# Third attention stage: the value product of a step in two visits of both key halves instead of four visits of one

## The chip, the cores and the metric

The kernel runs on one core of one Trainium2 chip. The metric is the device time of one execution in microseconds; lower is better. The engines that matter are TensorE (PE in the profile; its weight loads have a line of their own, PEld), VectorE (DVE), ScalarE (ACT) and the DMA queue that SyncE (SP) issues.

## What is computed

Four transformer blocks with cross-attention run one after the other on `x` (8 sequences, 256 tokens, 512 features), with a context of the same size. All is float32. The third is the one that is changed: grouped attention with 32 query heads and 8 key/value heads of 16 features, then a residual and a layer norm.

```
q = hidden @ Wq + bq;  k = ctx @ Wk + bk;  v = ctx @ Wv + bv
q -> (b, 8 kv heads, 4 groups, 256, 16);  k, v -> (b, 8 kv heads, 256, 16)
scores = einsum('bkgld,bksd->bkgls', q, k) * 0.25 + mask
attn = softmax(scores, -1)
out = einsum('bkgls,bksd->bkgld', attn, v)      # the "value product"
x = out @ Wo + bo + hidden;  y = layer_norm(x) * gamma + beta
```

The first block (attention with 16 heads and an MLP), the second (one head) and the fourth (16 heads) are not changed, though the first and the fourth are built by the same function `attention_phase`, with `GQA` false.

## The kernel before

Each engine has a program of its own, written out by hand, and they meet through semaphores. `attention_phase` walks over "bodies" v = 0 to 9. Body v does the projections and scores of sequence v (the front), the softmax tail, value product and part of the output of sequence v-1 (the back), and the last output product of sequence v-2. So v = 0 has only a front, v = 1 a front and a back, v = 2 to 7 all three (a hardware loop runs five of them), v = 8 no front, v = 9 only the output.

In the third stage a body has four steps g (STEPS), each of eight heads (HS), and a step has four pairs of heads p (NPAIR = 4). TT = 2: 256 queries or keys are two tiles of 128. For each pair TensorE issues, in this order (the function `body` under `block.tensor`):

- one seventh of the projection of this step's queries (and keys at g = 0), L793, one to four matmuls;
- a visit to the value product, `head_outputs`, L813: four matmuls, one for each of four column groups of 32 (`ps[32*j:32*j+32]`). Pair p works on group w = p // 2 of four heads and on the half of the keys kt = p % 2. Each of these float32 matmuls shows in the trace as two records, so a visit is "x8". All four accumulate in the bank B_OT;
- eight transposes of the exponentials `Pb` of another step into two banks, L843 (four for kt = 0, four for kt = 1), which ACT (L490) and DVE (L607) then copy to `PTb`;
- at g = 0, p = 0 the transposes of y, L752;
- another seventh of the projection, L793, except at p = 3;
- the score matmuls of the pair, L872: two for each tile t, four in all, into the banks B_A + t. The first pair of matmuls of tile t waits until DVE has emptied that bank of the pair before (`dve_max`);
- at g = 1 and 2 a quarter of the output product, and at g = 3 a quarter of the V projection, L761, three matmuls.

After the four pairs TensorE turns the step's value product back, L911: it waits for `act_ot`, ACT's copy L485 of the bank B_OT. At g = 3 it first turns the next x (L752), which waits for `dve_e`, the last DVE operation on the projection (L678), then does the rest of V (L761, waits for DVE L663), then L911.

ACT's order within a pair is: at p = 3 first the projection's high part (L527, at g = 0 also L526) and the copy L485, which waits for `pe_pv`; then the copy L490 of the transposes; then four exponentials (L502), which wait for `dve_max`. DVE's order is: the copy L607, at p = 3 the projection's low part (L678, which waits for ACT's L527), then four passes L625 that add the mask and find the maximum, about 0.35 us each, `dve_max` being raised after each two. At g = 2 a copy of the mask (L618) stands before the first L625.

The bank for tile t of the scores is one and the same for all pairs, and the value product of a step reads `PTb` that was filled in the step before, all of it complete before the first visit.

Of the kernel before, what the change touches and what calls it, by code (L numbers as in the profile page):

```python
# [26 lines left out]
S = 256  # L27
TT = S // P
# [8 lines left out]
def wait(eng, sem, value):  # L37

    if isinstance(value, int) and value <= 0:
        return  # L40
    eng.wait_ge(sem, value)
# [92 lines left out]
def attention_phase(nc, c, A, L):  # L134
# [9 lines left out]
    HS, HD, GQA = L["heads"] // STEPS, L["hd"], L["gqa"]  # L144
    NPAIR = HS // 2
# [8 lines left out]
    ps, ident = c["ps"], c["ident"]  # L154
    B_QK, B_OT, B_A, B_PT = 0, 3, 4, 6
# [4 lines left out]
    with ExitStack() as ctx:  # L160
# [16 lines left out]
        if GQA:  # L177
            qst = al.sb("qst", [KROWS, STEPS, HS, S], F32R)
            kst = al.sb("kst", [KROWS, STEPS, 2, S], F32R)
            V = al.sb("V", [P, TT, NK // HD, 32])  # L180
            mask_next, maskN = al.sb("mask_next", [P, TT, S]), al.sb("maskN", [P, TT, S])
        else:
            st = al.sb("st", [P, STEPS, HS, 2, S], F32R)
            V = al.sb("V", [P, TT, D])
        Pb = al.sb("Pb", [P, TT, HS, S])
        PTb = al.sb("PTb", [P, 2, TT, HS, S])
# [57 lines left out]
        def ahead(v, u, of=len):  # L244

            return u * of(items(LOOP)) + count(LOOP, of) if v == LOOP else count(v, of)

        def item_no(v, u, key):
            return ahead(v, u) + items(v).index(key)
# [25 lines left out]
        def back_step(vf, vb, g, lag):  # L275

            b, gg = (vf, g - lag) if g >= lag else (vb, g - lag + STEPS)
            return None if b is None else (b, gg)

        def unit(b, g, i):  # L280

            return b * (STEPS * UNITS) + (g * UNITS + i)
# [445 lines left out]
        def _(pe):  # L728
# [12 lines left out]
            def bank_free(v, u, key):  # L741

                wait(pe, sem["dve_T"], before_in_bank(v, u, key))

            def turn(v, u, kind, src, n=None):

                for t in range(TT):
                    if n is not None:
                        ready(kind, n, t)
                    bank_free(v, u, (kind, t))  # L750
                    for k in range(KC):
                        last = nc.tensor.transpose(ps[:, T_BANK[kind, t], k * P:(k + 1) * P], src[:, t, k * P:(k + 1) * P], ident[:])  # L752
                    last.then_inc(sem["pe_T"], 1)
# [30 lines left out]
            def qk_product(g, part, of):  # L784

                operands = [(0, wq, xT, g * P)]
                if not GQA or g == 0:
                    operands.append((S, wk, cT, 0 if GQA else g * P))
                n = NM * len(operands)
                for m in range(part * n // of, (part + 1) * n // of):  # L790
                    (col0, w, aT, n0), i = operands[m // NM], m % NM
                    (a, h), k = PAIRS[i // KC], i % KC
                    last = nc.tensor.matmul(ps[:, B_QK, col0:col0 + S], w[:, a, k, n0:n0 + P], aT[:, h, k, :],  # L793
                                            start=(i == 0), stop=(i == NM - 1))
                if part == of - 1:
                    last.then_inc(sem["pe_qk"], 1)

            def head_outputs(v, u, vb, g, p):

                if p == 0:  # L800
                    if g == 0:

                        pe.wait_ge(sem["dve_T"], ahead(v, u) - 2 if nxt(v - 1) else ahead(v, u))
                    pe.wait_ge(sem["act_pt"], (vb * STEPS + g) * NPAIR + NPAIR)
                    pe.wait_ge(sem["dve_pt"], (vb * STEPS + g) * NPAIR + NPAIR)
                    wait(pe, sem["act_ot"], vb * STEPS + g)
                w, kt = p // TT, p % TT
                for j in range(4):
                    if GQA:
                        lhsT = V[:, kt, 2 * g + w, :]  # L810
                    else:
                        lhsT = V[:, kt, (4 * g + j) * HD:(4 * g + j + 1) * HD]
                    last = nc.tensor.matmul(ps[32 * j:32 * j + 32, B_OT, w * S:(w + 1) * S], lhsT,  # L813
                                            PTb[:, g % 2, kt, 4 * w + j, :], start=(kt == 0), stop=(kt == TT - 1))
                if p == NPAIR - 1:
                    last.then_inc(sem["pe_pv"], 1)

            def body(v, vf, vb, vo, u):
                F, B, O, N = front(v), back(v), outp(v), nxt(v)
                for g in range(STEPS):  # L820
                    if F:
                        if g == 0:

                            pe.wait_ge(sem["dve_T"], ahead(v, u) - (2 if v else 0))
                        wait(pe, sem["dve_e"], vf * STEPS + g)

                    sa = back_step(vf, vb, g, 2)
                    sp_ = back_step(vf, vb, g, 3)
                    for p in range(NPAIR):
                        if F:  # L830
                            qk_product(g, 2 * p, 2 * NPAIR - 1)
                        if B:
                            head_outputs(v, u, vb, g, p)
                        if sp_ is not None:

                            b, gg = sp_
                            for kt in range(TT):
                                pe.wait_ge(sem["act_exp"], unit(b, gg, 2 * p + 2))

                                wait(pe, sem["act_pt" if kt == 0 else "dve_pt"], (b * STEPS + gg) * NPAIR + p)  # L840
                                for hh in range(2):
                                    for t in range(TT):
                                        last = nc.tensor.transpose(ps[:, B_PT + kt, hh * S + t * P:hh * S + (t + 1) * P],  # L843
                                                                   Pb[:, t, 2 * p + hh, kt * P:(kt + 1) * P], ident[:])
                                last.then_inc(sem["pe_pt"], 1)
                        if O and g == 0 and p == 0:

                            pe.wait_ge(sem["dve_T"], ahead(v, u) - (2 if nxt(v - 1) else 0))
                            turn(v, u, "y", y)
                        if F and p < NPAIR - 1:  # L850
                            if g == 0 and p == 0:

                                pe.wait_ge(sem["dve_T"], ahead(v, u))
                            qk_product(g, 2 * p + 1, 2 * NPAIR - 1)
                        if sa is not None:

                            b, gg = sa
                            if v == 0 and g == 2 and p == 0:

                                pe.wait_ge(sem["w_lo"], 4 * KC)  # L860
                            if p == 0:
                                pe.wait_ge(stacked[gg], b * (16 * n_reads) + 16 * n_reads)
                            for t in range(TT):

                                wait(pe, sem["dve_max" if GQA else "act_exp"], unit(b, gg, 2 * p + t - 1))
                                for hh in range(2):
                                    h = 2 * p + hh
                                    if GQA:
                                        lhsT, rhs = qst[0:KROWS, gg, h, t * P:(t + 1) * P], kst[0:KROWS, gg, h // 4, :]
                                    else:  # L870
                                        lhsT, rhs = st[0:KROWS, gg, h, 0, t * P:(t + 1) * P], st[0:KROWS, gg, h, 1, :]
                                    last = nc.tensor.matmul(ps[:, B_A + t, hh * S:(hh + 1) * S], lhsT, rhs, start=True, stop=True)  # L872
                                last.then_inc(sem["pe_a"], 1)
                        part = range(p * NM // NPAIR, (p + 1) * NM // NPAIR)
                        if O and g in (1, 2):

                            if p == 0:

                                pe.wait_ge(sem["dve_T"], item_no(v, u, ("y", g - 1)) + 1)
                                bank_free(v, u, ("O", g - 1))  # L880
                            token_product("O", g - 1, yT, wo, D, part)
                        if F and g == 3:

                            if p == 0:
                                bank_free(v, u, ("V", 0))
                                if v == 0:
                                    pe.wait_ge(sem["w_lo"], 3 * KC)
                            token_product("V", 0, cT, wv, NK, part)
                    if B and g < 3:
                        turn_outputs(v, u, vb, g)  # L890
                    if v == 0 and g < 2 and W_T:
                        turn_weights(2 + g)
# [13 lines left out]
            def turn_outputs(v, u, vb, g):  # L906
# [5 lines left out]
                last.then_inc(sem["pe_T"], 1)  # L912

            bodies(pe, body)


# [617 lines left out]
```

## Time and profile before

| | us |
|---|---|
| median of 3 runs | 1937.88 |
| lowest and highest | 1937.35 and 1939.92 |
| the profiled execution | 1939.85 |
| span of the profiled execution | 1937.9 |
| PE busy | 1737.8 |
| DVE busy | 1059.4 |
| ACT busy | 959.2 |

The span goes from the first to the last instruction; 1.95 us of the profiled execution's own time lie around it. Times in the trace are microseconds from the start of the span. The third stage lies between about 1017 and 1532 us: v = 1 from 1072, the bodies v = 2 to 7 from 1126 to 1466, each 56.6 us apart, v = 8 to 1507. A busy share counts what the profile records as an instruction in flight; it does not say who waits for whom, which the timeline and the waits do.

### The profile page before, as it was taken

The page shows a single profiled execution, that of the slowest core. Times are in us where ns is not written, and L with a number is a line of the kernel's source. Part 1 is how long each engine was busy: PE and PEld are TensorE (multiplying, and loading weights), DVE is VectorE, ACT ScalarE, POOL GpSimd, SP SyncE. Part 2 cuts the span into 40 slices and gives each one's busy share as a digit, 9 for nine tenths or more (in the row PEclk, how much of TensorE's full clock was granted, in tenths as well). Part 3 has the DMA queues.
Part 4 walks back from the last instruction along what each step waited for, and adds up shares of the span by engine and source line. Part 5 has one row for each costly group of instructions (what it writes and reads, how often), then busy time and mean ns, then how long its engine had stood idle before and what let it go on. Part 6 is the DMA issues. An engine that isn't in the chain of part 4 may idle for free. (4 is left out here: it accounts for less than half of the span.)

```text
span 1937.9 us, 34883 instructions
## 1 busy us (share of the span) xinstructions
PE 1737.8 (90%) x11889; PEld 1414.0 (73%) x11889; DVE 1059.4 (55%) x2932; ACT 959.2 (49%) x2488; POOL 281.9 (15%) x248
## 2 busy tenths in 40 slices
PE   4999999848999999699985899999999489999997
PEld 3777778737888888569975677777776377888885
DVE  5666666544422321124434778888786366666654
ACT  3656555625222222122324777777776156655653
POOL 3111112021312211000001001110111411111100
PEclk9999999978999999899995999999998699999999
DMA  6545555433110110313226333434332355555552
GB/s 205 160 144 163 162 166 166 131 115 130 44 66 12 53 44 1 114 38 127 97 79 173 93 95 103 111 77 97 93 89 45 132 183 159 163 167 153 163 148 82
DMA packets 129183, 220.20 MB, mean 114 GB/s; under 512 B 12397, under 2 KB 47690, under 8 KB 129098
## 3 DMA queue, kind: packets, MB, share of 16 engines
q1 hardware_dynamic: 129098, 219.09, 37.7%
q8 instruction: 51, 0.84, 0.2%
q14 instruction: 34, 0.28, 0.1%
HBM read 153.96 MB, written 65.08 MB: 113 GB/s over the span
## 5 line engine op out<-in xcount | busy, mean ns | idle before, releaser
L505 ACT ACTIVATE l_Pb<-ps,l_negmax 128x256 f32<-128x256 f32 x512 | 235.6, 473 | 204.8 <-DVE l_negmax L630 204.8
L607 DVE COPY l_PTb<-ps 128x512 f32<-128x512 f32 x256 | 176.3, 689 | 274.1 <-PE ps L843 273.8
L843 PEld LDWEIGHTS ps<-ident,l_Pb 128*128 128x128 f32 x2048 | 223.1, 142 | 104.5 <-issue 90.6
L843 PE MATMUL ps<-ident,l_Pb 128*128 128x128 f32 x2048 | 283.3, 282 | 1.3 <-ACT l_PTb L490 1.3
L502 ACT ACTIVATE l_Pb<-l_Pb,l_negmax 128x256 f32<-128x256 f32 x512 | 218.5, 497 | 94.3 <-DVE l_negmax L625 93.8
L793 PE MATMUL ps<-l_xT,l_wq 128*128 128x256 f32 x1152 | 216.3, 309 | 20.1 <-DVE l_E L682 6.1
L793 PEld LDWEIGHTS ps<-l_xT,l_wq 128*128 128x128 f32 x1152 | 166.9, 198 | 33.6 <-DVE l_E L682 12.7
L625 DVE CUSTOM_DVE_ANT_0 l_Pb<-ps,l_maskN 128x256 f32<-128x256 f32 x512 | 187.1, 420 | 1.0 <-issue 0.9
L1158 PE MATMUL ps<-mlp_w,mlp_gT 128*128 128x512 f32 x768 | 185.8, 391 | 0.0
L1144 PE MATMUL ps<-mlp_xT,mlp_w 128*128 128x512 f32 x768 | 184.5, 392 | 1.4 <-DVE mlp_xT L1088 1.4
L490 ACT ACTIVATE l_PTb<-ps 128x512 f32<-128x512 f32 x256 | 151.5, 592 | 60.2 <-PE ps L843 58.1
L630 DVE TENSOR_REDUCE l_negmax<-ps 128x2 f32<-128x512 f32 x256 | 164.2, 681 | 23.0 <-PE ps L872 23.0
L1144 PEld LDWEIGHTS ps<-mlp_xT,mlp_w 128*128 128x128 f32 x768 | 145.5, 190 | 32.2 <-DVE mlp_xT L1088 1.8
L761 PE MATMUL ps<-l_wo,l_yT 128*128 128x512 f32 x576 | 158.7, 406 | 9.2 <-DVE l_yT L578 5.0
L813 PE MATMUL ps<-l_PTb,l_V 128*32 128x256 f32 x2048 | 163.4, 393 | 3.1 <-DVE l_y L706 2.3
L1158 PEld LDWEIGHTS ps<-mlp_w,mlp_gT 128*128 128x128 f32 x768 | 143.3, 188 | 29.3
L1106 DVE TENSOR_TENSOR mlp_gT<-mlp_gf,mlp_gT 128x512 fp32r<-128x512 f32 x64 | 50.8, 799 | 206.7 <-ACT mlp_gT L1053 206.7
L1050 ACT ACTIVATE mlp_gf<-ps,cols 128x512 f32<-128x512 f32 x64 | 44.1, 689 | 220.9 <-PE ps L1144 220.9
L761 PE MATMUL ps<-l_wv,l_cT 128*128 128x512 f32 (+1 forms) x576 | 126.3, 358 | 15.2 <-DVE l_V L666 5.5
L793 PE MATMUL ps<-l_cT,l_wk 128*128 128x256 f32 x864 | 132.8, 290 | 0.0
L761 PEld LDWEIGHTS ps<-l_wo,l_yT 128*128 128x128 f32 x576 | 104.2, 196 | 27.1 <-DVE l_yT L578 5.6
L793 PEld LDWEIGHTS ps<-l_cT,l_wk 128*128 128x128 f32 x864 | 121.5, 199 | 3.3
(167 smaller groups left out, 2408.8 us busy)
## 6 DMA issues: line engine op xcount, KB each, us to landing
split<-l_E SPq DMA_DIRECT2D x64, 512.0 KB, 2.6
l_st<-split SPq DMA_DIRECT2D x128, 256.0 KB
l_cin<-in_ctx SPq DMA_DIRECT2D x32, 512.0 KB, 5.1
l_st<-split SPq DMA_DIRECT2D x128, 128.0 KB
hidden<-l_xo SPq DMA_DIRECT2D x24, 512.0 KB, 3.1
l_xin<-hidden SPq DMA_DIRECT2D x24, 512.0 KB, 4.1
l_xres<-hidden SPq DMA_DIRECT2D x24, 512.0 KB, 4.7
l_qst<-split SPq DMA_DIRECT2D x96, 128.0 KB
```

The costliest lines, as they stand in the source:

```text
L490: nc.scalar.activation(PTb[:, sp_[1] % 2, 0, 2 * p:2 * p + 2, :], ps[:, B_PT, :].rearrange("p (h s) -> p h s", h=2), ACT.Copy).then_inc(se ...
L502: last = nc.scalar.activation(Pb[:, t, h], Pb[:, t, h], ACT.Exp, bias=negmax[:, t, h:h + 1], scale=-1.0)
L505: last = nc.scalar.activation(Pb[:, t, h], ps[:, B_A + t, (h % 2) * S:(h % 2 + 1) * S], ACT.Exp, bias=negmax[:, t, h:h + 1], accum_out=sum ...
L607: nc.vector.tensor_copy(PTb[:, sp_[1] % 2, 1, 2 * p:2 * p + 2, :], ps[:, B_PT + 1, :].rearrange("p (h s) -> p h s", h=2)).then_inc(sem["dv ...
L625: last = nc.vector.tensor_tensor_reduce(Pb[:, t, h], ps[:, B_A + t, (h % 2) * S:(h % 2 + 1) * S], maskN[:, t, :], -1.0, 3.0e38, ALU.add, A ...
L630: nc.vector.tensor_reduce(negmax[:, t, 2 * p:2 * p + 2], ps[:, B_A + t, :].rearrange("p (h s) -> p h s", h=2), AX_X, ALU.max, negate=True) ...
L761: last = nc.tensor.matmul(ps[:, T_BANK[kind, t], 0:width], aT[:, a, k, t * P:(t + 1) * P], w[:, b, k, :], start=(m == 0), stop=(m == NM - 1))
L793: last = nc.tensor.matmul(ps[:, B_QK, col0:col0 + S], w[:, a, k, n0:n0 + P], aT[:, h, k, :], start=(i == 0), stop=(i == NM - 1))
L813: last = nc.tensor.matmul(ps[32 * j:32 * j + 32, B_OT, w * S:(w + 1) * S], lhsT, PTb[:, g % 2, kt, 4 * w + j, :], start=(kt == 0), stop=(k ...
L843: last = nc.tensor.transpose(ps[:, B_PT + kt, hh * S + t * P:hh * S + (t + 1) * P], Pb[:, t, 2 * p + hh, kt * P:(kt + 1) * P], ident[:])
L1144: last = nc.tensor.matmul(ps[:, B_F + j % F_RING, :], w1[:, wa, k, j * P:(j + 1) * P], xT[:, xa, k, :], start=(a == 0 and k == 0), stop=(a ...
L1158: last = nc.tensor.matmul(ps[:, B_O + t, :], gT[:, ga, j % G_RING, t * P:(t + 1) * P], w2[:, wa, j, :], start=(a == 0 and j == 0), stop=(a ...
```

## The change

In `head_outputs`, for the third stage alone (`GQA`), a visit goes over both halves of the keys: eight matmuls ("x16" in the trace) instead of four. Visits are made at p = 0 (heads of group w = 0) and p = 2 (w = 1), none at p = 1 and p = 3. The matmuls, their operands and their order among each other stay; `pe_pv` is raised after the visit of p = 2. Nothing else changes: no other instruction, wait or DMA.

```diff
-                w, kt = p // TT, p % TT
-                for j in range(4):
-                    if GQA:
-                        lhsT = V[:, kt, 2 * g + w, :]
-                    else:
-                        lhsT = V[:, kt, (4 * g + j) * HD:(4 * g + j + 1) * HD]
-                    last = nc.tensor.matmul(ps[32 * j:32 * j + 32, B_OT, w * S:(w + 1) * S], lhsT,
-                                            PTb[:, g % 2, kt, 4 * w + j, :], start=(kt == 0), stop=(kt == TT - 1))
-                if p == NPAIR - 1:
+                w = p // TT
+                for kt in range(TT) if GQA else (p % TT,):
+                    for j in range(4):
+                        if GQA:
+                            lhsT = V[:, kt, 2 * g + w, :]
+                        else:
+                            lhsT = V[:, kt, (4 * g + j) * HD:(4 * g + j + 1) * HD]
+                        last = nc.tensor.matmul(ps[32 * j:32 * j + 32, B_OT, w * S:(w + 1) * S], lhsT,
+                                                PTb[:, g % 2, kt, 4 * w + j, :], start=(kt == 0), stop=(kt == TT - 1))
+                if p == (2 if GQA else NPAIR - 1):
                     last.then_inc(sem["pe_pv"], 1)
...
                     for p in range(NPAIR):
                         if F:
                             qk_product(g, 2 * p, 2 * NPAIR - 1)
-                        if B:
+                        if B and (not GQA or p % TT == 0):
                             head_outputs(v, u, vb, g, p)
```

## Rows read from the trace of the kernel before

**Rows 1.** The page's busy times: line of TensorE.
```profile
PE 1737.8 (90%) x11889; PEld 1414.0 (73%) x11889; DVE 1059.4 (55%) x2932; ACT 959.2 (49%) x2488; POOL 281.9 (15%) x248
```

**Rows 2.** Windows, one middle body: busy times, then clock, DMA share and GB/s.
```profile
1239.00:1296.00 57.00, 54.30 (x473) 43.33 (x472) 46.40 (x214) 41.95 (x95) 8.73 (x8) 1.00 0.41 100
```

**Rows 3.** Waits of TensorE, 1070 to 1535: total us, times, longest.
```profile
PE ps L911 <- ACT l_OTs L485: 12.1, 11, 1.1
...
PE ps L752 <- DVE l_E L678: 3.8, 6, 0.7
...
PE ps L843 <- ACT l_PTb L490: 0.9, 2, 0.5
```

**Rows 4.** Timeline of TensorE, a step g = 1: start, length, instructions.
```profile
1317.86 1.09 PE L843 MATMUL ps<-ident,l_Pb 128*128 128x128 f32 x8
...
1320.51 0.64 PE L813 MATMUL ps<-l_PTb,l_V 128*32 128x256 f32 x8
1321.08 1.09 PE L843 MATMUL ps<-ident,l_Pb 128*128 128x128 f32 x8
...
1323.19 0.60 PE L911 MATMUL ps<-ident,l_OTs 128*128 128x128 f32 x4
```

**Rows 5.** Timeline of ACT in the same step.
```profile
1320.42 1.71 ACT L502 ACTIVATE l_Pb<-l_Pb,l_negmax 128x256 f32<-128x256 f32 x4 [0.94 <-DVE l_negmax L625]
1322.03 0.45 ACT L527 ACTIVATE l_E<-ps,cols 128x256 fp32r<-128x256 f32 x1
1322.39 0.58 ACT L485 ACTIVATE l_OTs<-ps 128x512 f32<-128x512 f32 x1
```

**Rows 6.** Timeline of TensorE, v = 0, g = 3: a pair without a visit.
```profile
1061.87 0.46 PE L793 MATMUL ps<-l_xT,l_wq 128*128 128x256 f32 x2
1062.16 1.03 PE L843 MATMUL ps<-ident,l_Pb 128*128 128x128 f32 x8
...
1064.04 0.45 PE L793 MATMUL ps<-l_xT,l_wq 128*128 128x256 f32 x2
```

**Rows 7.** Timeline of TensorE, v = 1, g = 3: the same pair with a visit.
```profile
1114.18 0.45 PE L793 MATMUL ps<-l_xT,l_wq 128*128 128x256 f32 x2
...
1115.13 1.09 PE L843 MATMUL ps<-ident,l_Pb 128*128 128x128 f32 x8
...
1117.05 0.45 PE L793 MATMUL ps<-l_xT,l_wq 128*128 128x256 f32 x2
```

**Rows 8.** Timeline of TensorE, v = 8, g = 3: four visits with nothing between.
```profile
1503.23 1.93 PE L813 MATMUL ps<-l_PTb,l_V 128*32 128x256 f32 x32
```

**Rows 9.** Timeline of TensorE, a step g = 0 of a middle body.
```profile
1303.03 0.64 PE L872 MATMUL ps<-l_kst,l_qst 65*128 65x256 f32 x4
1303.51 0.64 PE L793 MATMUL ps<-l_cT,l_wk 128*128 128x256 f32 x4
...
1304.65 1.09 PE L843 MATMUL ps<-ident,l_Pb 128*128 128x128 f32 x8
...
1310.25 0.63 PE L911 MATMUL ps<-ident,l_OTs 128*128 128x128 f32 x4 [1.13 <-ACT l_OTs L485]
```

**Rows 10.** Timeline of DVE there: the end of the first pair's maxima.
```profile
1302.76 0.08 DVE L625 DVE_READ_ACCUMULATOR2_ANT l_negmax<- 128x1 f32 x1
```

**Rows 11.** Timeline of ACT there: the copy that L911 waits for.
```profile
1309.53 0.58 ACT L485 ACTIVATE l_OTs<-ps 128x512 f32<-128x512 f32 x1
```

**Rows 12.** Timeline of ACT, v = 1, g = 2: the first pair's exponentials.
```profile
1100.70 1.71 ACT L502 ACTIVATE l_Pb<-l_Pb,l_negmax 128x256 f32<-128x256 f32 x4 [1.44 <-DVE l_negmax L625]
```

**Rows 13.** Windows, seam of v = 1 and 2, columns as in rows 2.
```profile
1126.00:1128.00 2.00, 2.00 (x14) 0.98 (x12) 1.38 (x2) 0.81 (x2) 0.00 (x0) 0.50 1.01 130
```

**Rows 14.** Timeline of TensorE, v = 8, g = 0: the first visit.
```profile
1467.55 1.08 PE L813 MATMUL ps<-l_PTb,l_V 128*32 128x256 f32 x8 [0.87 <-DVE l_y L700]
```

**Rows 15.** Timeline of ACT, v = 8, g = 2: the copy L485.
```profile
1501.21 0.60 ACT L485 ACTIVATE l_OTs<-ps 128x512 f32<-128x512 f32 x1 [1.14 <-PE ps L813]
```

## The prediction, as it was put on record

> **What bounds the kernel now.** I read the page's busy times first: TensorE is busy 90% of the span, DVE 55%, ACT 49% [rows 1]. In a middle body of the third stage it is 54.3 of 57 us, with DVE at 46.4 and ACT at 42.0 [rows 2]. That looks like a stage bound by TensorE, in which whatever shortens its stream shortens the time. So the next view is its waits [rows 3]. They are few, but they lie at the end of steps: eleven waits of L911 for ACT's copy L485, six waits of the x transposes for DVE's L678, and two of transposes for a copy of ACT. The question is what the end of a step hangs on where no wait shows, and for that I read the timelines of TensorE and ACT in a step g = 1 of a middle body.
>
> There the transposes of pair 2 start at 1317.86 (call such a moment T) and L911 at 1323.19, T + 5.33, without a wait [rows 4]. The other path from T to L911 goes over DVE and ACT: the transposes of pair 2 end, DVE copies them and takes the maxima of pair 2, ACT starts its exponentials at T + 2.56, is through them and at L527 at T + 4.17, and at L485 at T + 4.53 [rows 5]. In a step g = 0, where L911 does wait, it starts 0.72 after L485 [rows 9, 11]. So the ACT path ends at T + 5.25 and TensorE's own stream only 0.08 later. The reader is to see that from T on a shorter stream of TensorE is worth 0.08 us and no more: the engine is 95% busy and yet its work after pair 2 has almost no price. At g = 0 (wait of 1.13 [rows 9]) and g = 3 (waits of up to 0.7 on L678, which is itself released by L527 [rows 3]) it has none at all.
>
> **The change, part by part.** First the price of a visit. The pair of v = 0, g = 3 has the same work as that of v = 1, g = 3 but no visit. It takes 2.17 us from one L793 to the next, the other 2.87 [rows 6, 7]. A visit costs 0.70. Of that 0.66 falls before the transposes start (0.95 against 0.29) and the rest within them.
>
> What of it is streaming? A visit of eight records lasts 0.64 [rows 4], four visits with nothing between them 1.93 [rows 8]. That is 1.29 for three more visits, 0.43 each. So 0.43 is the work and 0.27 the price of going into the column groups and out again. The new visit is the old one and 0.43 more: 1.13 for two halves instead of 1.40. That the second half costs no more than 0.43 is shown by just the sequence of [rows 8], whose visits are in the order of the new ones. Over 64 visits that disappear (32 steps, two each), TensorE is relieved of 64 x 0.27 = 17 us of work.
>
> On switching: the Trainium skill, TensorEngine Tiling (Array Packing), Key Properties, says that a change of the tiling mode drains the engine. The trace agrees, with the 0.27 us above. By that rule alone, with TensorE as the bound, the time falls by those 17 us. On loading: the skill's TensorE: Matmul & The Clock Gate, The mechanism, has weight loads overlap with running matmuls only when the row group differs; here all use all rows. By that rule each further round would wait for the one before (rival 4). The 0.43 us for two rounds [rows 8] speak against it.
>
> Now where the pieces lie. Pair 0's and pair 2's visits grow by 0.43 each, pair 1's and pair 3's go (0.70 each).
> - Before T (pairs 0 to 2): 0.43 - 0.70 + 0.43 = +0.16. This is on the path that sets the step.
> - After T (pair 3): -0.70 on TensorE, of which 0.08 counts at g = 1 and 2, nothing at g = 0 and 3 or in v = 1. The remainder becomes wait before L911 or L752.
>
> So the plain sum is +0.16 for a step g = 0 or 3 or one of v = 1, and +0.08 for g = 1 or 2. The signal `pe_pv`, which now comes a pair earlier, gives nothing: ACT comes to L485 only behind its exponentials and L527, long after pair 2's visit. `E` and the DMAs that follow it hang on the same ACT path and move with it.
>
> Then there are waits that do not show before, because pair 0 becomes longer and pair 1 shorter. DVE must have emptied the score bank of pair 0 before pair 1 uses it.
> - g = 0 of v = 2 to 7: DVE's last maximum of pair 0 ends at 1302.84 [rows 10]. It follows the y transposes, so it moves by 0.43 to 1303.27. Pair 1's L872 starts at 1303.03 and takes 0.48 [rows 9]; it would move by 0.43 - 0.70 to 1302.76, its second tile 0.24 later to 1303.00. It waits 0.3 or a little more. This step costs 0.16 + 0.33 = 0.49.
> - g = 1 and 2 together: 0.08 + 0.08, and at g = 2, where the mask copy delays DVE, I estimate a wait of 0.1 more: 0.25.
> - g = 3: 0.16.
> - v = 1, g = 2: the transposes of pair 2 already wait for ACT [rows 3], whose exponentials of pair 0 wait for DVE [rows 12]. All of that hangs on the transposes of pair 0 and moves by 0.43. g = 1 lies between 0.16 and 0.43; I take 0.3. With g = 0 and 3 at 0.16, v = 1 costs 1.05.
> - v = 2 and v = 8 begin at half clock, 1.2 GHz: granted 0.50 at the seam [rows 13], and a visit of 1.08 instead of 0.64 at v = 8 [rows 14]. There the second half costs about 0.86. v = 2 pays 0.4 more; v = 8, g = 0, which waits for ACT as above [rows 3], pays 0.86.
> - v = 8, g = 1: as above, 0.2. At g = 2 there are no scores and ACT itself waits for TensorE at L485 [rows 15]. Here alone the whole relief counts: 2 x 0.43 - 2 x 0.70 = -0.54. g = 3 already has its four visits in a row: 0.
>
> Sum: 6 x (0.49 + 0.25 + 0.16) = 5.4; v = 1: 1.05; half clock at v = 2: 0.4; v = 8: 0.86 + 0.2 - 0.54 = 0.5. Together +7.4 us. The profiled execution took 1939.85 (span 1937.9 and 1.95 around it), 2 us above the median of the runs; on that it makes 1947.3, on the median of 1937.88 it makes 1945.3. I say 1945.
>
> Bounds. The price of a visit is known to a few hundredths. If none of the new waits comes, the sum is 6 x (0.16 + 0.08 + 0.08 + 0.16) = 2.9, v = 1 at 0.64, and v = 2 and v = 8 at about 0.4: +4. If at every step the whole 0.43 of pair 0 is passed on (as in v = 1, g = 2), it is 30 x 0.43 = 13. I take the value between, since each wait was placed by its own rows.
>
> **The rivals.**
> 1. TensorE is the bound after all, and the relief counts: 64 x 0.27 = 17 us, 1921. For it: 95% busy, and most steps g = 1 and 2 show no wait of L911. Against it: the ACT path is only 0.08 shorter there. It decides if ACT reaches L485 by T + 3.9 instead of T + 4.53, which needs an earlier start of the exponentials of pair 2, and these follow T. Half of it would do for "faster".
> 2. The clock falls at the seams of the middle bodies. Before, it stayed at 1.00 there (rows 2 spans such a body) and fell once, between v = 1 and v = 2 [rows 13]. The idle time before the x transposes grows from 0.7 to 1.4 us at the five seams between middle bodies, just ahead of the other waits there. [rows 13] show 2 us at half clock around the first visit, so 1 us lost there, an estimate of 0.2 for what lies on either side, and 0.43 for the added half, which would run at half clock too [rows 14]: about 1.6, five times 8, and 1953. It decides from two or three seams on.
> 3. The plain sum without new waits: +4, about 1941.5, on the border of what is measurable.
> 4. The weight loads of the added half wait until the matmuls ahead of them have ended. A round of four column groups then costs what one costs alone, 0.64 - 0.21 = 0.43, instead of 0.21 [rows 4, 8]; two added rounds at both visits of 32 steps make 64 x 2 x 0.21 = 27 us, 1965, or half of that if only the border between the halves waits. Against it stand [rows 8], where such borders are crossed without it. This is what the rule on loading from the Trainium skill, TensorE: Matmul & The Clock Gate, The mechanism, would make of the change.
>
> **How the numbers follow.** A measurement of this kernel tells 0.2%, 3.9 us, from no change. Forecast (step ends on the ACT path, with new waits): 0.55. Rival 1: 0.08. Rival 2: 0.14. Rival 3: 0.21, half of it below the 3.9. Rival 4: 0.02. This gives faster 0.07, same 0.15, slower 0.78 (a little of rival 1 is too weak to be seen). The range must hold 8 in 10: from 1939, which takes in most of rival 3, to 1953, which takes in the clock falling at most seams.
>
> **What the profile after would show.** PE busy time falls by some 15 us or more while the span grows. L813 appears as x16 of about 1.07 us at pairs 0 and 2. Every L911 of v = 1 to 7 shows a wait for L485, about 0.6 us at g = 1 and 2 and 1.8 at g = 0; L752 of the x turn waits 1.4 for L678. T to L911 stays at 5.25 at g = 1 and 2, 5.60 at g = 0. A middle body takes 57.5 us instead of 56.6. L872 of pair 1 waits for DVE at g = 0. I am wrong if L911 at g = 1 starts less than 5 us after T, if pair 1 runs without waits (then rival 3), or if the granted clock of the middle bodies is below 1.00.

## The result, and the profile after

The changed kernel takes 1966.43 us (median of 4 runs, 1964.54 to 1970.0), the kernel before 1938.90 on the same chip: a ratio of 1.0138 with an interval of 1.0119 to 1.0156, 27.5 us slower. The forecast was 1945, in a range of 1939 to 1953. The direction is right, the size is not.

The page of the changed kernel, TensorE's busy time and then its granted clock in 40 slices of the span, with the clock line of the kernel before behind it:

```profile
PE 1751.6 (89%) x11889; PEld 1437.9 (73%) x11889; DVE 1062.3 (54%) x2932; ACT 961.9 (49%) x2488; POOL 281.6 (14%) x248
...
PEclk9999999979999999899977999898988789999999
...
PEclk9999999978999999899995999999998699999999
```

Against [rows 1], TensorE is busy for 14 us more with the same instructions, where at least 15 us less were forecast. The clock lines say why. The middle bodies of the third stage lie in the slices 24 to 30; before (last line) these are all 9s, and after, three of the seven are 8s. Matmuls at a lower clock last longer, and this hides the relief. The waits of TensorE in that stage (1070 to 1565; columns: total us, count, longest):

```profile
PE ps L912 <- ACT l_OTs L485: 23.6, 24, 1.8
...
PE ps L752 <- DVE l_E L678: 7.8, 6, 1.3
...
PE ps L761 <- DVE l_V L663: 5.5, 8, 2.8
```

[rows 3] had 12.1 us in eleven waits of the turn (L911, now L912) and 3.8 us in six of L752. Now 24 turns wait, and the two groups hold 15.5 us more. So the relief of TensorE is there, and it has become waiting.

Next a step g = 1 after, to be laid beside [rows 4] (start, duration, line, operation, tiles, records, and the idle time ahead of it):

```profile
1284.96 1.03 PE L844 MATMUL ps<-ident,l_Pb 128*128 128x128 f32 x8
...
1287.64 1.07 PE L814 MATMUL ps<-l_PTb,l_V 128*32 128x256 f32 x16
1288.64 1.10 PE L844 MATMUL ps<-ident,l_Pb 128*128 128x128 f32 x8
...
1293.89 0.63 PE L912 MATMUL ps<-ident,l_OTs 128*128 128x128 f32 x4 [0.46 <-ACT l_OTs L485]
```

The long visit lasts 1.07, as forecast (0.64 + 0.43). T is 1288.64, and the turn follows at T + 5.25: the same moment as the forecast had it, with a wait of 0.46 in front where 0.6 was said. The path over ACT ends the step, and what was taken from TensorE behind T is worth nothing.

Now the seam between two middle bodies and the step g = 0 behind it:

```profile
1244.86 1.06 PE L752 MATMUL ps<-ident,l_xin 128*128 128x128 f32 x8 [1.33 <-DVE l_E L678]
...
1248.47 1.07 PE L912 MATMUL ps<-ident,l_OTs 128*128 128x128 f32 x4
1249.34 1.91 PE L752 MATMUL ps<-ident,l_cin 128*128 128x128 f32 x8
1251.82 1.91 PE L814 MATMUL ps<-l_PTb,l_V 128*32 128x256 f32 x16
...
1258.60 0.50 PE L873 MATMUL ps<-l_kst,l_qst 65*128 65x256 f32 x2 [0.19 <-DVE l_negmax L625]
...
1260.50 1.09 PE L844 MATMUL ps<-ident,l_Pb 128*128 128x128 f32 x8
...
1266.11 0.63 PE L912 MATMUL ps<-ident,l_OTs 128*128 128x128 f32 x4 [1.83 <-ACT l_OTs L485]
1266.79 1.57 PE L814 MATMUL ps<-l_PTb,l_V 128*32 128x256 f32 x16
1268.28 1.97 PE L844 MATMUL ps<-ident,l_Pb 128*128 128x128 f32 x8
```

Here three forecast waits stand: 1.33 (1.4 said), 0.19 for DVE in pair 1 (0.3) and 1.83 (1.8), and T to turn is 5.61 (5.60). But the same operation on the same shape takes two times: the transposes last 1.09 at 1260.50 and 1.97 at 1268.28, the visit 1.91 at 1251.82 and 1.07 elsewhere. That is TensorE at half its clock, twice in one body. The same stretch in windows (columns: length; then busy us and records of PE, PEld, DVE, ACT, POOL; granted clock; DMA share; GB/s):

```profile
1186.00:1246.00 60.00, 54.80 (x476) 46.18 (x476) 47.97 (x223) 43.61 (x99) 8.71 (x8) 0.97 0.39 97
1246.00:1253.00 7.00, 6.74 (x39) 5.94 (x43) 5.53 (x16) 3.20 (x7) 0.90 (x2) 0.55 0.72 141
1253.00:1267.00 14.00, 11.97 (x110) 10.04 (x106) 10.16 (x44) 9.36 (x21) 7.81 (x6) 0.98 0.40 139
1267.00:1271.00 4.00, 4.00 (x30) 3.07 (x23) 2.14 (x12) 2.30 (x5) 0.00 (x0) 0.57 0.45 166
1271.00:1306.00 35.00, 33.08 (x291) 27.56 (x289) 27.27 (x134) 26.41 (x61) 0.00 (x0) 1.00 0.27 53
```

The clock is 0.55 for 7 us behind the seam's waits and 0.57 for 4 us behind the wait of 1.83. Those are the levels of 1.2 and 2.4 GHz with some of each. [rows 2] had 1.00 through such a body. The sum of (1 - granted clock) times the length, over windows of 2 us, is an upper bound of what half clock cost. From the x turn at the end of v = 0 to the last turn that waits for ACT (v = 8, g = 2) it is 6.8 us before, in two falls, at the seams of v = 1 and 2 and of v = 7 and 8. After the change it is 32.3 us in fourteen falls: two in v = 1, behind waits of 1.47 us at g = 1 and 2, one with the wait at g = 0 in five of the six middle bodies and in v = 8, and one at each of the six seams from v = 2 on. The x turns are 61.5 us apart in the three middle bodies v = 4, 5 and 6, which hold two falls each, and 59.4 and 58.4 in v = 2 and 3, which hold one; 56.6 was measured before (58.2 in v = 2, with its fall) and 57.5 forecast. The whole stretch takes 465.9 us where it took 438.7.

On this the Trainium skill, TensorE: Matmul & The Clock Gate, HAM oscillation, tells of a kernel whose clock fell anew with every tile, since every tile ended in a wait. The trace agrees in kind: the fall returns with each body. But those waits were for DMA, some 3 to 5 us long, and the ones here are 1.33 and 1.83 us.

So 20 us are to be explained by a clock, if the path accounts for the rest. The experiments separate the two.

### The profile page after: what moved, and what is told of

Same layout as the page of the kernel before. It is cut to its first block and busy times, and to the rows that moved or that the text cites. A ratio compares the mean times of both kernels' runs of the same rounds, so it can differ in the third digit from the quotient of the medians.

```text
span 1968.1 us, 34883 instructions
## 1 busy us (share of the span) xinstructions
PE 1751.6 (89%) x11889; PEld 1437.9 (73%) x11889; DVE 1062.3 (54%) x2932; ACT 961.9 (49%) x2488; POOL 281.6 (14%) x248
## 5 line engine op out<-in xcount | busy, mean ns | idle before, releaser
L844 PEld LDWEIGHTS ps<-ident,l_Pb 128*128 128x128 f32 x2048 | 230.5, 144 | 83.6 <-issue 66.0
L1145 PEld LDWEIGHTS ps<-mlp_xT,mlp_w 128*128 128x128 f32 x768 | 145.8, 190 | 32.3 <-DVE mlp_xT L1089 1.8
L814 PE MATMUL ps<-l_PTb,l_V 128*32 128x256 f32 x2048 | 158.6, 408 | 3.1 <-DVE l_y L706 2.3
L761 PEld LDWEIGHTS ps<-l_wv,l_cT 128*128 128x128 f32 x576 | 98.5, 201 | 34.4 <-issue 6.8
```

The lines of the kernel that those rows point to most:

```text
L761: last = nc.tensor.matmul(ps[:, T_BANK[kind, t], 0:width], aT[:, a, k, t * P:(t + 1) * P], w[:, b, k, :], start=(m == 0), stop=(m == NM - 1))
L1145: last = nc.tensor.matmul(ps[:, B_F + j % F_RING, :], w1[:, wa, k, j * P:(j + 1) * P], xT[:, xa, k, :], start=(a == 0 and k == 0), stop=(a ...
```

## The experiments

All kernels have the visits in a table, `VISITS = {pair: [(w, kt), ...]}`, where w is the group of four heads and kt the half of the keys; the lines behind it shift by one or two, and the turn L911 by twelve (L923) where fillers stand. The kernel before is `{0: [(0,0)], 1: [(0,1)], 2: [(1,0)], 3: [(1,1)]}` and the changed one `{0: [(0,0),(0,1)], 2: [(1,0),(1,1)]}`.

### The changed kernel with its waits filled

If the 20 us are the clock, they come back when TensorE has something to do in the waits. Twelve useless matmuls stand ahead of the turn at g = 0 and in all of v = 1, three at g = 1 and 2, nine at the seam. They write into banks that are free and due to be overwritten; all else is the changed kernel.

```diff
+                if GQA and g < 3 and front(v):
+                    filler(T_BANK["BT", g], 12 if g == 0 or v == 1 else 3)
                 pe.wait_ge(sem["act_ot"], (vb * STEPS + g) + 1)
...
+            def filler(bank, n):
+                for i in range(n):
+                    nc.tensor.matmul(ps[:, bank, 0:S], wq[:, 0, i % KC, 0:P], xT[:, 0, i % KC, :], start=True, stop=True)
```

> The changed kernel, with TensorE given useless work in the waits at the end of the steps: 128x256 matmuls into the bank that the following transposes overwrite anyway, 12 ahead of L911 at g = 0 and in all of v = 1, 3 ahead of L911 at g = 1 and 2, 9 ahead of the x transposes. Theory clock: of the 27 us that the change costs, some 20 come from TensorE at half clock, which it falls to after the longer waits at g = 0 and at the seam; with the waits filled the granted clock of the middle bodies is 1.00 and the time 1942 to 1950. Rival path: the steps are longer because of what stands before pair 2's transposes, and the half clock only lies where nothing depends on it; the time stays above 1962.

Measured: 1946.71 (9 runs), ratio 1.0043 (1.0030 to 1.0056), +7.5 us against the 1939.23 of the same chip. Waits, a seam, a step g = 0 and two stretches of one body each, in the filled kernel:

```profile
PE ps L923 <- ACT l_OTs L485: 4.5, 10, 1.1
```

```profile
1293.37 1.07 PE L752 MATMUL ps<-ident,l_xin 128*128 128x128 f32 x8 [0.22 <-DVE l_E L678]
...
1310.50 1.60 PE L914 MATMUL ps<-l_xT,l_wq 128*128 128x256 f32 x12
1312.41 0.66 PE L923 MATMUL ps<-ident,l_OTs 128*128 128x128 f32 x4 [0.31 <-ACT l_OTs L485]
...
1350.96 1.06 PE L752 MATMUL ps<-ident,l_xin 128*128 128x128 f32 x8 [0.22 <-DVE l_E L678]
```

```profile
1177.00:1234.00 57.00, 55.55 (x495) 47.15 (x494) 45.81 (x208) 41.55 (x95) 8.71 (x8) 1.00 0.41 99
1293.00:1351.00 58.00, 56.13 (x498) 47.43 (x497) 46.82 (x216) 42.56 (x97) 8.73 (x8) 1.00 0.40 97
```

The clock is 1.00 in these two bodies, and the bound of its loss from v = 1 to v = 8 is 6.8 us, from three falls, the same as before the change. The body takes 57.59 (1293.37 to 1350.96), 58.9 where one of the two falls lies in it, and the whole time is 19.7 us less, although TensorE does more work. The sum of the path, +7.4, is met by +7.5, and the body, forecast at 57.5, by 57.6. The other 20 us are the clock. That the sums agree so closely is in part luck. The fall at the seam of v = 1 and 2, which makes v = 2 of the kernel before 1.5 us longer than its other bodies and for which the forecast added 0.4, is missing in this trace, and one in v = 4 costs 1.3 in its place. Where no fall lies, a middle body is 0.97 longer than before (0.90 forecast) and v = 1 is 1.09 longer (1.05).

The control puts six such matmuls at g = 0 and in v = 1 and four at the seam into the kernel before, whose waits there are 1.13 and 0.7.

```diff
+                if GQA and g < 3 and front(v):
+                    filler(T_BANK["BT", g], 6 if g == 0 or v == 1 else 0)     # and filler(2, 4) at the seam
```

> The control: the kernel before with useless matmuls in its own waits (6 ahead of L911 at g = 0 and in v = 1, 4 at the seam). Its clock falls once in the seven seams, so there is at most that to win: 0 to 3 us less than before. If the filling made things faster in a way other than by the clock, it would show here as more than 4 us.

Measured: 1938.26 (10 runs), ratio 0.9988 (0.9977 to 0.9999), -1.7 us. Filling by itself does not make this kernel faster by anything like 20 us.

### One merged visit at a time

`merge01` merges pairs 0 and 1 alone, `merge23` pairs 2 and 3 alone:

```diff
-VISITS = {0: [(0,0),(0,1)], 2: [(1,0),(1,1)]}
+VISITS = {0: [(0,0),(0,1)], 2: [(1,0)], 3: [(1,1)]}    # merge01
+VISITS = {0: [(0,0)], 1: [(0,1)], 2: [(1,0),(1,1)]}    # merge23
```

> Only the half of the change in pairs 0 and 1: one visit with both key halves at pair 0, pairs 2 and 3 as before. Theory clock and path: pair 2's transposes come 0.27 us earlier in a step, except where DVE or ACT hold pair 1 (g = 0, v = 1), and pair 3's visit still covers the wait; the clock stays at 1.00, time 3 to 7 us below the kernel before. Rival: the longer first visit itself (through DVE's and ACT's later start on pair 0) is what makes the changed kernel slow; then this is 5 to 15 us slower than before.

> Only the half of the change in pairs 2 and 3: pairs 0 and 1 as before, one visit with both key halves at pair 2, none at pair 3. Theory clock: pair 2's transposes come 0.43 later in some 28 steps, of which 0.08 is had back at g = 1 and 2, 10 to 11 us; and the waits at the end of g = 0 and at the seam grow by 0.7 as in the changed kernel, so the clock falls there too and another 15 to 20 us come on top: 1962 to 1970. Rival path: no more than the 10 us, 1948 to 1951.

Measured: `merge01` 1935.68 (10 runs), ratio 0.9981 (0.9971 to 0.9990), -3.6 us; `merge23` 1971.35 (4 runs), ratio 1.0165 (1.0143 to 1.0187), +32 us, a little above what was expected. `merge01` at g = 0 and in a window:

```profile
1245.52 0.50 PE L874 MATMUL ps<-l_kst,l_qst 65*128 65x256 f32 x2 [0.19 <-DVE l_negmax L625]
...
1252.64 0.63 PE L913 MATMUL ps<-ident,l_OTs 128*128 128x128 f32 x4 [1.14 <-ACT l_OTs L485]
```

```profile
1230.00:1300.00 70.00, 65.54 (x579) 53.71 (x578) 58.15 (x253) 50.70 (x115) 12.31 (x12) 1.00 0.42 99
```

It has the new wait on DVE in pair 1 and the old 1.14 at the turn; the clock stays in the middle bodies. Both pairs lie ahead of T, so of the 0.27 that the merging saves some counts here: a middle body takes 56.13 us for 56.62, about half of 4 x 0.27. Some of the 3.6 can be the clock, whose bound is 3.4 for 6.8 us before. `merge23` moves 0.43 from behind T to ahead of it, and its waits before the turn are those of the changed kernel:

```profile
PE ps L913 <- ACT l_OTs L485: 23.6, 24, 1.8
```

Its clock bound is 32.5 us. So the loss comes with the merging of pairs 2 and 3, which takes pair 3's visit away.

`merge23_fill` is `merge23` with the same fillers.

```diff
 VISITS = {0: [(0,0)], 1: [(0,1)], 2: [(1,0),(1,1)]}
+filler: 12 at g = 0 and in v = 1, 3 at g = 1 and 2, 9 at the seam
```

> Both halves at pair 2 only, with the useless matmuls of the first filled kernel in its waits. Pair 2's transposes come 0.43 later in each step, nothing is gained before them. Path: a middle body 0.43 x 4 - 0.16 = 1.5 longer than before, 28 such steps and v = 8, 10 to 12 us: 1949 to 1952. The rest of the 32 us that this form cost without the filling is the clock's.

Measured: 1951.30 (4 runs), ratio 1.0062 (1.0047 to 1.0078), +11.8 us. The clock in its middle bodies:

```profile
1230.00:1300.00 70.00, 67.41 (x589) 56.07 (x589) 55.91 (x255) 50.66 (x116) 9.62 (x10) 1.00 0.37 90
```

With the clock kept, the halves add up within their intervals, which are 2 to 3 us wide to either side: -3.6 + 11.8 = 8.2, beside 7.5 for both in `after_fill`. 11.8 is also the size that the path asks for: 0.43 ahead of T in nearly each of 32 steps is at most 13.8. (The profiled execution is the fastest of the four, 1949.07; from the x turn of v = 0 to the turn of v = 8, g = 2 it is 7.7 us longer than before, with 3.4 us less of clock bound.)

### A visit taken away altogether

Less work should not make a kernel slower. `drop_pair3` leaves out pair 3's visit in the third stage, that is the second half of the keys for the second group of heads, from the kernel before; nothing is put in its place.

```diff
-VISITS = {0: [(0,0)], 1: [(0,1)], 2: [(1,0)], 3: [(1,1)]}
+VISITS = {0: [(0,0)], 1: [(0,1)], 2: [(1,0)]}
```

> The kernel before with pair 3's visit left out in the third stage and nothing put in its place: the value product of the second group of four heads lacks its second half of the keys, a sixteenth of the stage's matmuls is simply not done, and all else stays. By the path alone it is 1 to 2 us faster than before (0.08 at each g = 1 and 2, 0.7 where v = 8 has no scores). Theory clock: the waits of L911 and of the x transposes grow by 0.7 us just as in the changed kernel, the clock falls at most ends of g = 0 and most seams, and with less work the kernel takes longer: 1950 to 1960, granted clock below 1.00 in each middle body. Rival: the falls of the changed kernel come from the pattern of visits before pair 2, and this is 1937 to 1939.

Measured: 1946.23 (8 runs), ratio 1.0031 (1.0018 to 1.0044): +6.7 us with 32 visits fewer. That is slower, as expected, but by less than the 11 us or more of the expectation, which also had falls at most seams. Around the turn at g = 0, windows and timeline:

```profile
1236.00:1254.00 18.00, 15.39 (x135) 12.85 (x132) 15.30 (x59) 12.71 (x29) 8.73 (x8) 1.00 0.59 152
1254.00:1260.00 6.00, 5.91 (x40) 4.83 (x40) 4.58 (x25) 3.72 (x9) 0.00 (x0) 0.72 0.58 197
1260.00:1294.00 34.00, 31.72 (x270) 26.14 (x265) 26.41 (x128) 25.62 (x59) 0.00 (x0) 1.00 0.27 50
```

```profile
1254.09 0.63 PE L913 MATMUL ps<-ident,l_OTs 128*128 128x128 f32 x4 [1.83 <-ACT l_OTs L485]
...
1255.33 1.86 PE L845 MATMUL ps<-ident,l_Pb 128*128 128x128 f32 x8
```

One fall in each of the six middle bodies, right behind the wait of 1.83, and none at their seams; the bound is 15.4 us in all, 8.6 more than before. This is the second fall of the changed kernel by itself. From the turn of g = 0 to that of g = 1 it takes 14.44 us (1254.09 to 1268.53) for 12.94 before, so one fall costs 1.5 of its bound of 1.7; the other three steps of the body are within 0.1 of what they were. Nothing ahead of T has changed here: a visit less behind T, and the longer wait in its place, is enough to bring the clock down.

### Which wait has to be filled

Three fillings of the changed kernel: the seam alone (`fill_seam`: 0, 0, 9 matmuls), the ends of the steps alone (`fill_end`: 12, 3, 0), and only g = 0 and v = 1 (`fill_g0`: 12, 0, 0).

```diff
-filler(..., 12 if g == 0 or v == 1 else 3)  and 9 at the seam      # after_fill
+no filler ahead of the turn,  9 at the seam                        # fill_seam
+filler(..., 12 if g == 0 or v == 1 else 3),  none at the seam      # fill_end
+filler(..., 12 if g == 0 or v == 1 else 0),  none at the seam      # fill_g0
```

> The changed kernel with the useless matmuls only ahead of the x transposes (9 at the end of each body). The profile of the changed kernel shows two falls of the clock in most bodies: at the seam (some 5 to 7 us at half clock) and after the wait of L911 at g = 0 (some 3 us). Theory: each place that is filled keeps its own clock; filling the seam gets back most, 10 to 15 of the 20 us, time 1951 to 1957, and the fall after g = 0 stays. Rival: what counts is how busy TensorE is over the whole step or body; then filling one place is of little use and both falls stay, 1960 or more.

> The changed kernel with the useless matmuls only ahead of L911 (12 at g = 0 and in v = 1, 3 at g = 1 and 2), none at the seam. Theory: the fall after g = 0 goes, the one at the seam stays; 5 to 9 us of the 20 come back, 1957 to 1962.

> The changed kernel with 12 useless matmuls ahead of L911 at g = 0 and in v = 1 alone, none at g = 1 and 2 and none at the seam. With the waits of g = 1 and 2 filled too, nearly all the falls at the seam had gone as well, though its own wait was left. If it is the waits of g = 1 and 2 (0.46 us each) that help to bring the clock down at the seam, the seam falls come back here: two thirds of the bodies with a fall there, 1955 to 1962. If a fall after g = 0 is what leads to the next one at the seam, filling g = 0 is enough: 1948 to 1954.

| | median, us | ratio (interval) | x turn of v = 0 to turn of v = 8, g = 2 | clock bound there |
|---|---|---|---|---|
| before | 1938.90 | | 438.7 | 6.8 |
| changed | 1966.43 | 1.0138 (1.0119 to 1.0156) | 465.9 | 32.3 |
| `fill_seam` | 1958.81 | 1.0106 (1.0086 to 1.0126) | 456.3 | 17.1 |
| `fill_end` | 1951.71 | 1.0058 (1.0040 to 1.0076) | 445.9 | 6.8 |
| `fill_g0` | 1948.27 | 1.0048 (1.0032 to 1.0065) | 446.3 | 6.8 |
| `after_fill` | 1946.71 | 1.0043 (1.0030 to 1.0056) | 445.6 | 6.8 |

The intervals of the last three overlap, and in their traces the stage takes the same time within 0.7 us; the 5 us between their medians is not made there.

The first two expectations missed: both took the falls at the two places as independent. Filling the seam brings back some 8 us only, filling the ends of steps some 15, and with these filled all falls at the seams of the middle bodies but one are gone too, although its wait is as long as ever. `fill_g0` shows how little is needed (waits of TensorE there):

```profile
PE ps L923 <- ACT l_OTs L485: 10.0, 22, 1.1
...
PE ps L752 <- DVE l_E L678: 7.2, 6, 1.3
```

The waits at g = 1 and 2 and the 1.3 at the seam are all back, and the clock falls once in the middle bodies and not ten times; one place per body, filled (in v = 1 three), saves 18 us. The fall behind g = 0 thus goes with the next at the seam. Why the seam's wait is harmless without it is not settled; `drop_pair3`, which falls at g = 0 and not at the seam, speaks against a simple chain from one to the other. Nor does the wait of 1.83 decide alone: in `fill_seam` it stands in all seven bodies v = 1 to 7, and the clock falls with it in four.

### The long visits where TensorE waits

The reading says: what lies behind T is free, what lies ahead of T costs its full length. Then the two long visits belong at pairs 1 and 3. `late` does that: ahead of T then stands one visit of 1.13 where three of 0.70 stood, 0.97 less, and behind it one of 1.13 for one of 0.70.

```diff
-VISITS = {0: [(0,0),(0,1)], 2: [(1,0),(1,1)]}
+VISITS = {1: [(0,0),(0,1)], 3: [(1,0),(1,1)]}
```

> Two visits per step as in the change, but at pairs 1 and 3 in place of 0 and 2. Theory clock and path: pair 2's transposes come 0.27 earlier, and the longer visit of pair 3 lies where TensorE waits at g = 0 and 3 (wait of L911 at g = 0 about 0.7 instead of 1.1); at g = 1 and 2 TensorE's own stream sets L911 and the whole relief of 0.54 counts. Clock at 1.00 in the middle bodies, 8 to 13 us below the kernel before. Rival: a visit with both halves is itself slower than two, or DVE and ACT cannot follow; then not faster than before.

Measured: 1925.04 (4 runs), ratio 0.9929 (0.9910 to 0.9948): 14.2 us faster than the kernel before and some 41 faster than the changed one, with the same instructions as the latter, two visits of 1.07 to a step. It was expected 8 to 13 faster, on a path reckoned with only 0.27 less ahead of T. Timeline at its seams and two turns, and then its waits:

```profile
1228.25 1.06 PE L752 MATMUL ps<-ident,l_xin 128*128 128x128 f32 x8 [0.64 <-DVE l_E L678]
...
1246.17 0.63 PE L913 MATMUL ps<-ident,l_OTs 128*128 128x128 f32 x4 [0.70 <-ACT l_OTs L485]
...
1255.44 1.07 PE L815 MATMUL ps<-l_PTb,l_V 128*32 128x256 f32 x16
...
1258.55 0.60 PE L913 MATMUL ps<-ident,l_OTs 128*128 128x128 f32 x4
...
1283.45 1.06 PE L752 MATMUL ps<-ident,l_xin 128*128 128x128 f32 x8 [0.61 <-DVE l_E L678]
```

```profile
PE ps L913 <- ACT l_OTs L485: 7.1, 10, 0.8
...
PE ps L845 <- ACT l_PTb L490: 4.8, 14, 1.1
```

The waits at the turn are shorter than before the change (0.70 at g = 0, not 1.13), the clock bound is 3.4 for 6.8 before, so that up to 3.4 of the gain can be the clock and not the path, and the body takes 55.2 us (1228.25 to 1283.45) instead of 56.6. Four such bodies make 5.6 of the 14 us; v = 1 and 2 together are 4.8 shorter by their x turns (106.4 for 111.2), and v = 7 and 8 up to the turn of g = 2 are 4.4 shorter. A body is shorter by 1.4, not by 4 x 0.97 = 3.9. Two things that took from it are in the rows: the turn of g = 1, at 1258.55, does not wait, so TensorE's own stream behind T, now some 0.4 longer, counts there, and transposes now wait for ACT's copy, 4.8 us in all. Step by step the body gains 0.61 at g = 0, 0.56 at g = 1, 0.16 at g = 2 and 0.12 at g = 3; how the small gains of the last two come about stays open.

`late_fill` asks whether its waits leave anything to fill.

```diff
 VISITS = {1: [(0,0),(0,1)], 3: [(1,0),(1,1)]}
+filler: 5 at g = 0 and in v = 1, none at g = 1 and 2, 4 at the seam
```

> The fastest form so far, visits with both halves at pairs 1 and 3, with 5 useless matmuls ahead of L911 at g = 0 and in v = 1 and 4 ahead of the x transposes. Its clock fell once in the middle bodies and once before v = 8, for which at most 2 to 4 us can come back: 1921 to 1926. If the ends of steps are at the edge of a fall in other runs, the spread of its times is narrower too.

Measured: 1926.35 (5 runs), ratio 0.9932 (0.9918 to 0.9945): nothing gained, just outside the range of 1921 to 1926. The bound of its clock loss stays at 3.4.

### All four parts in one visit

`one3` puts the whole value product of a step into pair 3, behind T.

```diff
-VISITS = {0: [(0,0),(0,1)], 2: [(1,0),(1,1)]}
+VISITS = {3: [(0,0),(0,1),(1,0),(1,1)]}
```

> All four parts of a step's value product in one visit at pair 3. Path: another 0.27 of relief against the kernel with visits at pairs 1 and 3; pair 2's transposes come as much as 2.1 us earlier as far as DVE and ACT let them, and TensorE's own stream after them is 1.3 longer, 6.6 against ACT's 5.25, so that TensorE sets the end of each step and does not wait for L911; clock 1.00. If DVE and ACT follow, 28 steps win 0.27 to 0.5 more than at pairs 1 and 3: 1912 to 1920. Rival: with three pairs without a visit in a row, ACT's 2.1 us and DVE's 2.0 us a pair become the bound, mostly in v = 1 and at g = 0 and 3 where TensorE has 2.2 us a pair or less, and the visit at pair 3 then adds its whole length: 1925 to 1935.

Measured: 1946.33 (5 runs), ratio 1.0039 (1.0022 to 1.0055), +6.3 us, beyond both ranges (1912 to 1920, or 1925 to 1935). Its waits and one step:

```profile
PE ps L845 <- ACT l_PTb L490: 12.9, 24, 1.1
PE ps L874 <- DVE l_negmax L625: 6.6, 26, 0.7
PE ps L793 <- DVE l_E L678: 4.9, 9, 0.6
```

```profile
1248.53 1.09 PE L845 MATMUL ps<-ident,l_Pb 128*128 128x128 f32 x8 [0.54 <-ACT l_PTb L490]
...
1250.86 1.93 PE L815 MATMUL ps<-l_PTb,l_V 128*32 128x256 f32 x32
```

The visit of 1.93 is four parts at the known price, and the clock stayed at 1.00 through the middle bodies. But pairs 0 to 2 without visits come too fast for the other engines: the scores wait for DVE, the transposes for ACT, 24.4 us in these three groups. At g = 1 the turn follows T by 6.64 us, 1.31 more than before and as expected, but of the 2.1 us of visits taken away between one turn and the next T only 0.75 is gained (6.86 for 7.61). The visits ahead of T had also been the cover of ACT and DVE. So "everything behind T is free" holds only until TensorE's stream there becomes the longer one.

## Why the prediction was wrong

- **What bounds the kernel:** right. T to turn was 5.25 and 5.61 where 5.25 and 5.60 were said, in spite of a lighter TensorE.
- **Price of a visit:** right. The long one lasts 1.07 and the sequence of its column groups costs no more than [rows 8] had it; rival 4 is out. Its 1965 is near the measured 1966 by chance. In `after_fill` TensorE is busy for 1751.6 us, of which the 198 filler records at 0.13 each (1.60 for twelve) are 26; without them some 1725, 12 or 13 less than before, not quite the 15 and more. In `late`, with the same two visits and no fillers, it is 1721.1, which is 16.7 less, up to 3.4 of it the clock's.
- **Waits:** those at g = 0, at g = 1 and at the seam came as forecast within 0.15 us.
- **The sum on the path, +7.4:** right in size, +7.5 in `after_fill` (in part by falls that cancel, as said there), and it falls on the pairs as said: pairs 0 and 1 gain a little, pairs 2 and 3 lose. It was not the whole.
- **The step that failed: rival 2**, the falls of the clock, which the sum of +7.4 puts at nothing in the middle bodies. It was given 0.14, though the prediction's own longer waits were its cause, and priced at 1.6 us a seam, 8 in all. Measured are 20, for three reasons. Four of the five falls at the seams of middle bodies lasted about 7 us, with 0.55 granted, 0.45 x 7 = 3.2 us as an upper bound each; the prediction took 2 us of half clock from [rows 13], a window that holds only part of its fall, which lasted 3.4 us. The clock fell a second time in most bodies, behind the wait of L911 at g = 0, a place that rival 2 did not name although the forecast had just lengthened it from 1.13 to 1.8. And it fell twice in v = 1, which makes v = 1 3.3 us longer than in `after_fill` (57.4 for 54.1). Twelve falls more than before stand where five were reckoned.
- **Rival 1**, TensorE as the bound, is refuted: 17 us less of its work gave no gain, and in `drop_pair3` less work made the kernel 6.7 us slower. **Rival 3**, no new waits, is refuted by the waits in the timeline.

The prediction said that it would be wrong if the granted clock of the middle bodies fell below 1.00. That is what happened. The evidence was at hand. Besides the fall of [rows 13] the kernel before has a longer one at the seam of v = 7 and 8, around the stage's longest wait for another engine, and the prediction names only what it does to v = 8. The wait in the timeline, and a window inside the fall (columns as in [rows 2]):

```profile
1463.01 2.79 PE L761 MATMUL ps<-l_wv,l_cT 128*128 128x128 f32 x12 [2.15 <-DVE l_V L663]
...
1464.00:1468.00 4.00, 3.13 (x20) 2.48 (x20) 1.84 (x10) 0.00 (x0) 0.91 (x2) 0.50 0.54 108
```

The clock is below 1.00 there for about 10 us, a bound of 5.1 us. Both falls stood beside waits, and waits were what the change made longer.

## What to carry to other kernels

Ask of each piece of work whether it lies ahead of the moment on which the end of the step hangs or behind it: moving 0.43 us per step ahead of it cost its full length, removing 0.70 behind it was worth nothing, and the same two long visits put one pair later turned +27.5 us into -14.2. Where a change lengthens the waits of a TensorE that is 95% busy, put a price on the clock at every one of them, not only at the longest seam; here it was worth 20 us and more than the whole path. A few useless matmuls in such waits are a quick test of it: in one wait per middle body and three in v = 1 they took back 18 of the 20 us.

## What the runs showed of the hardware

- A wait of 1.83 us once in a body of 58 us can be enough for a fall of the clock to half, with TensorE busy for over 90% of the body (`drop_pair3`). Of the 28 waits of 1.83 at g = 0 (v = 1 to 7 of the changed kernel, `merge23`, `drop_pair3`, `fill_seam`) 21 came with a fall, none of the four in v = 1 among them; of the 14 of 1.13 to 1.14 at the same place (kernel before, `merge01`) none did.
- The seam's wait of 1.33 (1.32 to 1.37 in `drop_pair3`) came with a fall at all five seams in the changed kernel and in `merge23`, at one of five in `fill_g0` and in `fill_end`, and at none in `drop_pair3`; with that wait cut to 0.22, `after_fill` still has a fall at two seams. The length of a wait alone does not decide, and what else does stays open.
- The granted clock was 0.55 over 7 us and 0.57 over 4 us behind such waits, while TensorE was busy for 6.74 and 4.00 us of them.
- Sixteen records over four column groups in 1.07 us and 32 in 1.93: the price is that of the entry and exit (0.27) and the rounds (0.21 to 0.22 each).
